# Layer 1's head of a two-layer transformer kernel in another order: maxima in a row, norms by square root and a Newton step, all of the second half rotated on GpSimd

## The chip, the cores and the metric

One Trainium2 chip, 8 cores in two dies of four. The program runs on all 8 cores; each core computes one of the 8 samples of the batch, and no core waits for another. The metric is the device time in microseconds of the slowest core.

## The reference, cut to what matters

Two transformer blocks follow each other on x of shape 8 x 512 x 512, float32. The change lies in the second one, between its modulation and its attention:

```python
def rmsnorm(x, w, eps=1e-6):
    v = jnp.mean(x * x, axis=-1, keepdims=True)
    return w * (x * jax.lax.rsqrt(v + eps))
h = modulate(rmsnorm(x, norm1_w), sh_msa, sc_msa)
qkv = (h @ qkv_w.T).reshape(B, N, 3, H, D)          # N = 512, H = 16 heads, D = 32
q, k, v = (qkv[:, :, 0], qkv[:, :, 1], qkv[:, :, 2])
q = rmsnorm(q, q_norm_w)                            # by head
k = rmsnorm(k, k_norm_w)
q_r, k_r = apply_rope3d(q[..., :30], k[..., :30], positions)
q = jnp.concatenate([q_r, q[..., 30:]], axis=-1)
k = jnp.concatenate([k_r, k[..., 30:]], axis=-1)
attn = softmax(einsum('bnhd,bmhd->bhnm', q, k) * D ** -0.5)
o = einsum('bhnm,bmhd->bnhd', attn, v)
```

The first block has the same parts without this norm and rotation, with a hidden layer of 2048. Both end with a hidden layer and an update of x.

## The kernel before, in words

All work of a core is a list of steps that `schedule()` writes out by hand; every engine walks the list and does its own part of each step, so the list is the order on each queue, SyncE's DMAs included. Semaphores with named keys tie the engines. float32 operands are split into a high and a low part, and a product is three passes (L640, L641, L644) per chunk of 128, 12 of 512 columns for a product of one tile. Weights come in pieces of 1 MB through three slots (`raw`): the piece three places later in `weight_pieces()` is loaded when a piece has been split (`split`: high part, L474, then low part, L486) or, for the modulation's pieces ("mod"), when TensorE has read it.

The last steps of layer 0 are `("a", 0, 15)` (product, activation on ScalarE L1045, its split on VectorE), then for each of four tiles of 128 rows `last` (the rest of the product), `update` (VectorE, L1257 and L1260), `stats` (square on ScalarE, inverse root on GpSimd), `apply` (ScalarE, L915) and `turn` (transposes, L744). Between them stand `mod_rows` for layer 1's three mod pieces, `mod_out` with three small operations on VectorE (L1115, L1118, L1121) and the modulation (`modulate`, ScalarE L985 and VectorE L1178). On GpSimd, `ones` sets two rows of the tile `keys` (L1290), which the scores need.

The head of layer 1 works in two halves of the heads (half 0: groups 0 and 1; half 1: groups 2 and 3), each in four tiles (half, t):

- `Q` is a tile's product of q and k; ScalarE copies it (L996) and squares it (`square`, L1002); VectorE sums the squares by head (`rms`, L1189); GpSimd takes the inverse root of the sums (`rms`, L1265 and a power at L1267); then `rope` scales and rotates the tile (L515 to L528), for half 0 and for tile (1, 0) on VectorE, for (1, 1) to (1, 3) on GpSimd.
- `qT` transposes q or k of a group of four heads (L783); ScalarE and VectorE split it (L992, L1183); `stack` brings it by DMA into the tiles `queries` and `keys`; `v` is a tile's product of v.
- `maximum(g, t)` is two times two passes (L806) into four banks, of which VectorE reads two at a time (L1202) to get the row maxima; `rows` turns them (L813, L1015, L1207) and brings them into `queries` by DMA.
- `scores` (L824) are then one pass for each head and tile of keys, ScalarE takes exp (L1025), and `values` and `sums` (L834, L842) follow. The loop over groups has the transposes of group 2 (`q(2)`, `k(2)`) behind the third tile's scores of group 0, and there the second half's tiles must have been rotated.

`occupy` gives TensorE transposes whose result nobody reads; `exp_table` has ScalarE load the table of exp ahead of use.

## Time and profile before

| | |
|---|---|
| median of 3 runs | 475.06 us (475.05 to 475.61) |
| the profiled execution, its time | 475.25 us |
| its span, first to last instruction of the slowest core (core 0) | 473.2 us |
| spans of the eight cores | 469.3 to 473.2 us |
| TensorE busy | 443.9 us, 94% of the span |
| VectorE, ScalarE, GpSimd busy | 279.4, 199.4, 119.9 us (59%, 42%, 25%) |
| mean granted TensorE clock, by core | 0.978 to 0.985 |
| chain that ended last, by engine | TensorE 64%, issue 15%, VectorE 5%, ScalarE 5%, GpSimd 4% |

Times in the views are microseconds from the start of the span of core 0. PE is TensorE, PEld its weight loads, DVE VectorE, ACT ScalarE, POOL GpSimd, SP SyncE. A row of the timeline has start, length, engine, line, operation, what is written and read, and in brackets how long the engine was idle before it and who ended that. Matmuls are pipelined, so the length of one is longer than the distance to the next. The granted clock is 1.00 at 2.4 GHz and 0.50 at 1.2 GHz.

### The profile page before, as it was taken

The page shows a single profiled execution, that of the slowest core. Times are in us where ns is not written, and L with a number is a line of the kernel's source. Part 1 is how long each engine was busy: PE and PEld are TensorE (multiplying, and loading weights), DVE is VectorE, ACT ScalarE, POOL GpSimd, SP SyncE. Part 2 cuts the span into 40 slices and gives each one's busy share as a digit, 9 for nine tenths or more (in the row PEclk, how much of TensorE's full clock was granted, in tenths as well). Part 3 has the DMA queues.
Part 4 walks back from the last instruction along what each step waited for, and adds up shares of the span by engine and source line. Part 5 has one row for each costly group of instructions (what it writes and reads, how often), then busy time and mean ns, then how long its engine had stood idle before and what let it go on. Part 6 is the DMA issues. An engine that isn't in the chain of part 4 may idle for free.

```text
span 473.2 us, 6136 instructions; the slowest of 8 cores (469.3 to 473.2 us)
## 1 busy us (share of the span) xinstructions
PE 443.9 (94%) x2258; PEld 294.0 (62%) x2258; DVE 279.4 (59%) x358; ACT 199.4 (42%) x326; POOL 119.9 (25%) x119
## 2 busy tenths in 40 slices
PE   1999999999999999999989898899999999999996
PEld 1676653333566888888668765334336578888874
DVE  3288745758468836444377778776664467424135
ACT  3271264577348233521563343545673755002110
POOL 6030032124135200200329688442531200000000
PEclk9999999999999999999989898879999999999999
DMA  8878922465236583222052054284522345200002
GB/s 195 255 225 255 206 95 57 101 138 179 89 55 214 97 280 112 90 89 90 7 193 89 1 134 98 47 214 122 103 91 90 113 165 180 75 1 0 1 0 89
DMA packets 31334, 54.86 MB, mean 116 GB/s; under 512 B 3701, under 2 KB 6005, under 8 KB 31306
## 3 DMA queue, kind: packets, MB, share of 16 engines
q1 hardware_dynamic: 30298, 54.40, 40.8%
q8 instruction: 18, 0.29, 0.3%
q10 hardware_dynamic: 1008, 0.08, 0.2%
q14 instruction: 10, 0.08, 0.1%
HBM read 40.71 MB, written 1.05 MB: 88 GB/s over the span
## 4 chain that ended last, share of the span: by engine, by line
PE 64%; issue 15%; DVE 5%; ACT 5%; POOL 4%; POOLq 3%; DMA 2%; DVEq 1%; SPq 0%; ACTq 0%
PE psum L640 9%; PE psum L644 9%; PE psum L641 9%; PE psum L834 6%; PE psum L824 5%; PE psum L842 5%; PE psum L806 4%; PE psum L672 3%; PE psum L674 3%; PE psum L673 3%; POOL sinv L1267 3%; DVE row_max L1202 2%; DMA raw<-in_mod 2%; ACT probs L1025 2%; POOLq L1266 1%
## 5 line engine op out<-in xcount | busy, mean ns | idle before, releaser
L1202 DVE TENSOR_REDUCE row_max<-psum 128x2 f32<-128x1024 f32 x64 | 75.1, 1216 | 21.0 <-PE psum L806 21.0
L1025 ACT ACTIVATE probs<-psum 128x512 f32<-128x512 f32 x128 | 66.1, 603 | 39.6 <-PE psum L824 39.6
L640 PE MATMUL psum<-h_high,w_high 128*128 128x512 f32 (+1 forms) x176 | 69.6, 396 | 1.0 <-ACT h_high L985 0.8
L641 PE MATMUL psum<-h_low,w_high 128*128 128x512 f32 (+1 forms) x168 | 65.5, 390 | 0.0
L644 PE MATMUL psum<-h_high,w_low 128*128 128x512 f32 (+1 forms) x168 | 65.5, 390 | 0.0
L672 PE MATMUL psum<-stacks,qk 128*128 128x512 f32 (+1 forms) x108 | 42.3, 392 | 0.2 <-DVE stacks L486 0.2
L674 PE MATMUL psum<-stacks,qk 128*128 128x512 f32 (+1 forms) x108 | 42.1, 390 | 0.0
L673 PE MATMUL psum<-stacks,qk 128*128 128x512 f32 (+1 forms) x108 | 42.1, 390 | 0.0
L824 PE MATMUL psum<-stacks 98*128 98x512 f32 x128 | 40.9, 440 | 0.3 <-DVE row_max L1202 0.2
L640 PEld LDWEIGHTS psum<-h_high,w_high 128*128 128x128 f32 (+1 forms) x176 | 32.8, 186 | 10.0 <-issue 2.4
L486 DVE TENSOR_TENSOR w_low<-raw,w_high 128x2048 fp32r<-128x2048 f32 (+1 forms) x15 | 34.7, 2316 | 5.9 <-ACT w_high L474 5.5
L824 PEld LDWEIGHTS psum<-stacks 98*128 98x128 f32 x128 | 22.5, 196 | 24.9 <-issue 14.8
L644 PEld LDWEIGHTS psum<-h_high,w_low 128*128 128x128 f32 (+1 forms) x168 | 31.2, 186 | 7.1
L641 PEld LDWEIGHTS psum<-h_low,w_high 128*128 128x128 f32 (+1 forms) x168 | 31.3, 186 | 6.7
L834 PE MATMUL psum<-probs,values 128*32 128x512 f32 x256 | 35.4, 626 | 0.0
L842 PE MATMUL psum<-probs,ones 128*32 128x512 f32 x256 | 34.1, 606 | 0.0
L1244 DVE TENSOR_TENSOR full<-psum,full 128x512 f32<-128x512 f32 (+1 forms) x11 | 7.6, 691 | 44.0 <-PE psum L644 44.0
L806 PE MATMUL psum<-qk 32*128 32x512 f32 x128 | 26.0, 520 | 6.7 <-DVE row_max L1202 3.7
L1048 ACT ACTIVATE full<-psum 128x512 f32<-128x512 f32 (+1 forms) x11 | 6.6, 599 | 57.1 <-PE psum L644 57.1
L640 PE MATMUL psum<-w_high,h_high 128*128 128x512 f32 x64 | 27.2, 425 | 2.3 <-ACT h_high L985 2.3
L1057 DVE CAST qk<-full 128x512 fp32r<-128x512 f32 (+1 forms) x27 | 13.1, 484 | 24.4 <-ACT full L1045 23.4
L1045 ACT ACTIVATE full<-psum,hid_bias 128x512 f32<-128x512 f32 x16 | 11.0, 689 | 38.6 <-PE psum L644 34.7
(154 smaller groups left out, 734.7 us busy)
## 6 DMA issues: line engine op xcount, KB each, us to landing
stacks<-qk SPq DMA_DIRECT2D x96, 128.0 KB, 2.4
raw<-in_mod SPq DMA_DIRECT2D x11, 1024.0 KB, 5.6
raw<-in_a SPq DMA_DIRECT2D x6, 1024.0 KB, 11.7
raw<-in_down SPq DMA_DIRECT2D x6, 1024.0 KB, 8.0
raw<-in_qk SPq DMA_DIRECT2D x3, 1024.0 KB, 10.4
raw<-in_v SPq DMA_DIRECT2D x2, 1024.0 KB, 8.3
raw<-in_proj SPq DMA_DIRECT2D x2, 1024.0 KB, 8.1
raw<-in_g SPq DMA_DIRECT2D x2, 1024.0 KB, 6.5
```

What stands on the lines that cost most here:

```text
L640: pe.matmul(target, sh, mh, start=(i == 0), stop=False)
L641: pe.matmul(target, *((sh, ml) if stage in (None, 2) else (sl, mh)), start=False, stop=False)
L644: mm = pe.matmul(target, *last, start=False, stop=(i == len(terms) - 1))
L672: pe.matmul(acc, hh, wh[0:w, c, :], start=first, stop=False)
L673: pe.matmul(acc, hh, wl[0:w, c, :], start=False, stop=False)
L674: return pe.matmul(acc, hl, wh[0:w, c, :], start=False, stop=final)
L806: mm = pe.matmul(bank[b + i], qk_high[rows, g, 0, qt * P:(qt + 1) * P], qk_high[rows, g, 1, :], start=True, stop=True)
L824: pe.matmul(bank[b], keys[0:AROWS, g % 2, h, kt * P:(kt + 1) * P], queries[0:AROWS, g % 2, h, :], start=True, stop=True).then_inc(*scored. ...
L834: mm = pe.matmul(bank[O_BANK][HD * h:HD * (h + 1), :], values[:, kt, dims], probs[:, kt % 2, h, :], start=(kt == 0), stop=(kt == TT - 1))
L842: mm = pe.matmul(bank[S_BANK][HD * h:HD * (h + 1), :], ones[:], probs[:, kt % 2, h, :], start=(kt == 0), stop=(kt == TT - 1))
L1025: act.activation(probs[:, kt % 2, h, :], bank[b], ACT.Exp, scale=SCALE).then_inc(*exped.post((l, g, kt, h)))
L1202: dve.tensor_reduce(row_max[:, g % 2, heads, qt], psum[:, b:b + 2, :], AX.X, ALU.max).then_inc(*max_read.post((l, g, qt, pair)))
```

## The change

The piece of v is loaded and split in layer 0 (after activation 15) instead of in layer 1's head, and the three mod pieces come after it. The rows of ones are brought by two DMAs of SyncE instead of GpSimd's memset. In the head, Q(1, 3) stands behind the maxima of the second tile; the maxima of group 0 stand in two pairs of tiles in a row, with the v products behind them; 4 occupying transposes stand for 14, and 7 more are gone. The inverse roots of the second half are made for two tiles at a time: ScalarE takes the square root (`root`), VectorE the reciprocal and one Newton step (`root_inverse`), and GpSimd no longer takes a power for them. All four tiles of the second half are rotated on GpSimd, (1, 0) and (1, 1) after `root_inverse(0)`, (1, 2) and (1, 3) after `root_inverse(1)`; VectorE rotates none in the loop. Constants, two tiles and three semaphores are added.

```diff
@@ weight_pieces @@
-    order += [("qk", 1, 1)] + mods(1, SHIFT_MSA, SCALE_MSA, GATE_MSA) + [("v", 1, 0)]
+    order += [("qk", 1, 1), ("v", 1, 0)] + mods(1, SHIFT_MSA, SCALE_MSA, GATE_MSA)
@@ schedule, head of layer 1 @@
-            s += [("ones",), ("gate_in", 3)] + [("high_part", ("v", 1, 0), c) for c in range(DC)]
+            s += [("ones",), ("gate_in", 3)]
...
-            s += Q(0, 0) + Q(0, 1) + [("rms", 0, 0), ("split", ("v", 1, 0), "parts", "dve")] + Q(0, 2)
+            s += Q(0, 0) + Q(0, 1) + [("rms", 0, 0)] + Q(0, 2)
...
-            s += [Q(1, t)[0] for t in range(1, TT)] + [("rope", 0, 3), ("rms", 1, 0), ("square", 1, 1)]
-            s += [("occupy", 14, 4), q(0), k(0), ("stack", l, 0), ("rms", 1, 1), ("square", 1, 2), v(0), maximum(0, 0), v(1), ("rms", 1, 2),
-                  ("square", 1, 3), maximum(0, 1), ("rms", 1, 3), v(2), maximum(0, 2), q(1), k(1), maximum(0, 3),
-                  ("exp_table", l)]
-            s += [v(3), ("rows", l, 0, next(ring)), ("stack", l, 1), maximum(1, 0), ("rope", 1, 1), ("rope", 1, 2),
-                  ("rope", 1, 3), ("occupy", 7, O_BANK), maximum(1, 1)]
+            s += [Q(1, 1)[0], Q(1, 2)[0], ("rope", 0, 3), ("rms", 1, 0), ("square", 1, 1)]
+            s += [("occupy", 4, O_BANK), q(0), k(0), ("stack", l, 0), ("rms", 1, 1), ("root", 0), ("square", 1, 2), v(0),
+                  maximum(0, 0), ("root_inverse", 0), maximum(0, 1), ("rope", 1, 0), ("rope", 1, 1)]
+            s += [Q(1, 3)[0], maximum(0, 2), maximum(0, 3), ("rms", 1, 2), ("square", 1, 3), v(1), ("rows", l, 0, next(ring)),
+                  q(1), k(1), ("stack", l, 1), ("rms", 1, 3), ("root", 1), v(2), maximum(1, 0), ("root_inverse", 1),
+                  ("exp_table", l), ("rope", 1, 2), ("rope", 1, 3), v(3), maximum(1, 1)]
...
-            pairs = {(0, 0): [pair(1, 2, 1)], (0, 1): [pair(1, 3, 1), ("rope", 1, 0)], (0, 2): [q(2), k(2)],
+            pairs = {(0, 0): [pair(1, 2, 1)], (0, 1): [pair(1, 3, 1)], (0, 2): [q(2), k(2)],
@@ schedule, splits in layer 0's products @@
-                      7: [("down", 0, 2)], 9: [("qk", 1, 0)], 11: [("down", 0, 3)], 13: [("qk", 1, 1)]}
+                      7: [("down", 0, 2)], 9: [("qk", 1, 0)], 11: [("down", 0, 3)], 13: [("qk", 1, 1)],
+                      15: [("v", 1, 0)]}
@@ build_program @@
-            return "pool" if half and t else "dve"
+            return "pool" if half else "dve"
@@ SyncE @@
+                elif kind == "ones":
+                    sp.wait_ge(*used(("down", 0, LAST[0] // 4)))
+                    r = AROWS - KROWS
+                    for i in range(2):
+                        sp.dma_start(keys[KROWS:AROWS, i, :, :].bitcast(F32).rearrange("p h (k n) -> p (h k) n", n=HD),
+                                     ones[0:r, :].unsqueeze(1).to_broadcast([r, GH * N // HD, HD])
+                                     ).then_inc(*ones_in.post(i))
@@ ScalarE @@
+                elif kind == "root":
+                    pair = step[1]
+                    act.wait_ge(*sum_ready.at((1, 2 * pair + 1)))
+                    act.activation(root[:, 2 * pair:2 * pair + 2, :], ssum[:, TT + 2 * pair:TT + 2 * pair + 2, :], ACT.Sqrt,
+                                   bias=eps[:]).then_inc(*root_ready.post(pair))
@@ VectorE @@
+                elif kind == "root_inverse":
+                    pair = step[1]
+                    i = slice(TT + 2 * pair, TT + 2 * pair + 2)
+                    guess, error = root[:, 2 * pair:2 * pair + 2, :], sinv[:, i, :]
+                    dve.wait_ge(*root_ready.at(pair))
+                    dve.reciprocal(guess, guess)
+                    dve.drain()
+                    dve.tensor_tensor(error, guess, guess, ALU.mult)
+                    dve.drain()
+                    dve.scalar_tensor_tensor(out=error, in0=ssum[:, i, :], scalar=EPS[1], in1=error,
+                                             op0=ALU.add, op1=ALU.mult)
+                    dve.drain()
+                    dve.tensor_scalar(error, error, -0.5, 1.5, ALU.mult, ALU.add)
+                    dve.drain()
+                    dve.tensor_tensor(sinv[:, i, :], guess, error, ALU.mult).then_inc(*root_inverted.post(pair))
@@ GpSimd @@
-                elif kind == "ones":
-                    pool.wait_ge(*used(("down", 0, LAST[0] // 4)))
-                    pool.drain()
-                    pool.memset(keys[KROWS:AROWS, :, :, :].bitcast(F32), 1.0)
-                    pool.drain().then_inc(*ones_set.post(1))
...
-                elif kind == "rms":
+                elif kind == "rms" and step[1] == 0:
...
-                    pool.wait_ge(*sum_ready.at((half, TT - 1)))
-                    pool.drain()
+                    pool.wait_ge(*root_inverted.at(t // 2))
```

What this does to the order on VectorE in the head, from the maxima of group 0 on. Before (`row_max` are the maxima, `qk` the low parts of transposed q and k, `ssum` the sums of squares):

```order
L1202 TENSOR_REDUCE row_max<-psum 128x2 [waits max_filled] x2
L1189 TENSOR_REDUCE ssum<-row 128x16 [waits squared]
L1202 TENSOR_REDUCE row_max<-psum 128x2 [waits max_filled] x2
L1189 TENSOR_REDUCE ssum<-row 128x16 [waits squared]
L1202 TENSOR_REDUCE row_max<-psum 128x2 [waits max_filled] x2
L1183 TENSOR_TENSOR qk<-psum,qk 128x512 [waits qk_high_done] x2
L1202 TENSOR_REDUCE row_max<-psum 128x2 [waits max_filled] x2
L1207 SCALAR_TENSOR_TENSOR max_low<-psum,max_high 16x128 [waits max_high_done]
L1202 TENSOR_REDUCE row_max<-psum 128x2 [waits max_filled] x8
L515 TENSOR_TENSOR raw<-raw,sinv 128x512 [waits inv_ready]
```

Now, at the same place:

```order
L1234 TENSOR_REDUCE row_max<-psum 128x2 [waits max_filled] x2
L1213 RECIPROCAL root<-root 128x32 [waits root_ready]
L1215 TENSOR_TENSOR sinv<-root 128x32
L1217 SCALAR_TENSOR_TENSOR sinv<-ssum,sinv 128x32
L1220 TENSOR_SCALAR sinv<-sinv 128x32
L1222 TENSOR_TENSOR sinv<-root,sinv 128x32
L1234 TENSOR_REDUCE row_max<-psum 128x2 [waits max_filled] x6
L1204 TENSOR_REDUCE ssum<-row 128x16 [waits squared]
L1239 SCALAR_TENSOR_TENSOR max_low<-psum,max_high 16x128 [waits max_high_done]
L1198 TENSOR_TENSOR qk<-psum,qk 128x512 [waits qk_high_done] x2
L1204 TENSOR_REDUCE ssum<-row 128x16 [waits squared]
L1234 TENSOR_REDUCE row_max<-psum 128x2 [waits max_filled] x2
```

The five operations of root_inverse come between the first tile's maxima and the next three tiles', a second time behind the last row shown, and the rotation (L515) is gone from this queue.

On GpSimd, the end of the second half's norms before, with the first of three rotated tiles:

```order
L1265 TENSOR_SCALAR sinv<-ssum 128x16 [waits sum_ready]
L1267 TENSOR_TENSOR sinv<-sinv,minus_half 128x16
L515 TENSOR_TENSOR raw<-raw,sinv 128x512 [waits sum_ready]
L521 TENSOR_TENSOR row<-raw,swap 128x256 x2
L525 TENSOR_TENSOR raw<-raw,turn 128x512
L528 TENSOR_TENSOR raw<-raw,row 128x512
L515 TENSOR_TENSOR raw<-raw,sinv 128x512 [waits sum_ready]
```

Now the first half's last norm stands there, and behind it the first of four rotated tiles:

```order
L1297 TENSOR_SCALAR sinv<-ssum 128x16 [waits sum_ready]
L1299 TENSOR_TENSOR sinv<-sinv,minus_half 128x16
L518 TENSOR_TENSOR raw<-raw,sinv 128x512 [waits root_inverted]
L524 TENSOR_TENSOR row<-raw,swap 128x256 x2
L528 TENSOR_TENSOR raw<-raw,turn 128x512
L531 TENSOR_TENSOR raw<-raw,row 128x512
L518 TENSOR_TENSOR raw<-raw,sinv 128x512 [waits root_inverted]
```

Four pairs of small operation and power have left this queue, and a tile waits for VectorE's root_inverse of its own pair instead of for all sums.

## Rows read from the trace of the kernel before

**Rows 1.** The chain of waits, at layer 1's first transposes: start us, us, what

```profile
268.09 1.94 PE psum L783 x8
```

**Rows 2.** Timeline, last products of layer 0: start us, us, engine line op out<-in, [idle before <-releaser]

```profile
209.57 0.69 ACT L1045 ACTIVATE full<-psum,hid_bias 128x512 f32<-128x512 f32 x1 [4.75 <-PE psum L644]
...
212.10 2.29 DVE L486 TENSOR_TENSOR w_low<-raw,w_high 128x2048 fp32r<-128x2048 f32 x1 [0.61 <-ACT w_high L474]
...
220.45 0.69 ACT L1045 ACTIVATE full<-psum,hid_bias 128x512 f32<-128x512 f32 x1 [4.75 <-PE psum L644]
...
223.42 0.69 DVE L1257 TENSOR_TENSOR probs<-psum,gate 128x512 f32<-128x512 f32 x1 [1.05 <-PE psum L674]
...
226.71 0.72 ACT L915 ACTIVATE probs<-x,rstd 128x512 f32<-128x512 f32 x1 [1.05 <-POOL rstd L1267]
...
228.67 0.60 PE L744 MATMUL psum<-ident,probs 128*128 128x128 f32 x4
```

**Rows 3.** Timeline, from layer 0 to layer 1, four engines

```profile
235.47 3.51 POOL L1290 MEMSET stacks<- 2x4096 f32 x1
...
236.32 1.07 PE L744 MATMUL psum<-ident,probs 128*128 128x128 f32 x8
...
236.74 2.26 DVE L1118 TENSOR_SCALAR modT<-modT 128x4 f32<-128x4 f32 x1
...
239.33 0.78 ACT L985 ACTIVATE probs<-psum,modT 128x512 f32<-128x512 f32 x1 [2.76 <-DVE modT L1121]
...
245.28 0.39 PE L640 MATMUL psum<-w_high,h_high 128*128 128x512 f32 x1
```

**Rows 4.** Timeline, the same place inside layer 1

```profile
374.51 1.07 PE L744 MATMUL psum<-ident,probs 128*128 128x128 f32 x8
...
374.93 0.17 DVE L1118 TENSOR_SCALAR modT<-modT 128x4 f32<-128x4 f32 x1
...
375.62 0.78 ACT L985 ACTIVATE probs<-psum,modT 128x512 f32<-128x512 f32 x1 [1.11 <-PE psum L744]
...
380.99 0.39 PE L640 MATMUL psum<-h_high,w_high 128*128 128x512 f32 x1
```

**Rows 5.** Tile sinv (min/median/max ns), then the timeline of layer 1's head

```profile
L1265 POOL TENSOR_SCALAR sinv<-ssum x8: 258/268/2242, 247.6 to 280.4; 128x16 f32<-128x16 f32 x8
...
264.32 1.69 PE L737 MATMUL psum<-ident 128*128 128x128 f32 x14
...
273.98 2.36 DVE L1202 TENSOR_REDUCE row_max<-psum 128x2 f32<-128x1024 f32 x2 [2.00 <-PE psum L806]
```

**Rows 6.** A table load (timeline); a reciprocal (groups: xcount | busy us, mean ns)

```profile
282.49 1.28 ACT L939 ACT_TABLE_LOAD   x1
...
L1219 DVE RECIPROCAL sum_inverse<-full 128x16 f32<-128x16 f32 x8 | 2.0, 254 | 0.7
```

**Rows 7.** Timeline of layer 1's head, GpSimd's rotations, then TensorE

```profile
283.93 1.05 POOL L515 TENSOR_TENSOR raw<-raw,sinv 128x512 f32<-128x512 f32 x1 [0.16 <-issue]
...
289.76 1.05 POOL L515 TENSOR_TENSOR raw<-raw,sinv 128x512 f32<-128x512 f32 x1 [0.16 <-issue]
...
290.68 1.34 PE L824 MATMUL psum<-stacks 98*128 98x512 f32 x4
...
303.79 1.09 PE L783 MATMUL psum<-ident,raw 128*128 128x128 f32 x8 [0.65 <-DVE raw L528]
```

**Rows 8.** Windows of 1 us: length, then busy us (count) of PE, PEld, DVE, ACT, POOL, granted clock, DMA share, GB/s

```profile
292.00:293.00 1.00, 0.51 (x5) 0.44 (x4) 0.36 (x1) 1.00 (x3) 0.86 (x2) 0.50 0.83 193
...
309.00:310.00 1.00, 1.00 (x12) 0.14 (x4) 1.00 (x2) 0.00 (x0) 1.00 (x1) 0.52 0.85 197
```

**Rows 9.** Cores: us from first to last instruction, mean granted TensorE clock

```profile
core 0: 473.2 us, clock 0.978
...
core 1: 470.2 us, clock 0.985
```

**Rows 10.** DMA issues of the page: count, KB each, median us to landing

```profile
raw<-in_a SPq DMA_DIRECT2D x6, 1024.0 KB, 11.7
```

More of the change, by code:

```diff
@@ L1275, in _ @@
                     pool.memset(minus_half[:], -0.5)
+                    pool.memset(eps[:], EPS[1])
                     pool.drain()
```

8 lines of the change are left out of this document (5 added, 3 removed).

## The prediction

> **What bounds the kernel now.** I read four views in this order. The table of engines says that TensorE is busy for 94% of the span, so a gain must take away one of its few waits or one of its slow stretches. The chain of waits then names the places: between 235 and 304 us it leaves TensorE several times, and the reader should see TensorE come back on the chain at 268.09, with the first transposes of q and k [rows 1], after a wait for VectorE's rotations; the transposes of group 2 waited for one too, as the fifth part tells. The timelines of the four engines give what each of them does there, and windows of 1 us give TensorE's clock. All times are of the slowest core's profiled execution.
>
> **First part: the v piece is split earlier.** Its high part is now ScalarE's and its low part VectorE's work right after the last activation of layer 0. An earlier piece shows the pattern: activation at 209.57, low part at 212.10, 2.29 long [rows 2]. The last activation is at 220.45, so the low part would run from 222.98 to 225.27, and the first update of x, at 223.42 now, is queued behind it: 225.2, 1.8 later. The norm chain behind that update moves with it, so the apply of 226.71 goes to 228.5 and ends at 229.2. TensorE reaches that tile's transposes at 228.67 and now has to wait: **+0.6** for everything behind them.
>
> **Second part: the rows of ones come by DMA.** GpSimd's memset ran 3.51 us from 235.47, and VectorE's L1118, four elements wide, took 2.26 us beside it [rows 3]; the same instruction inside layer 1, with GpSimd idle, took 0.17 [rows 4]. It stands before the modulation. Inside layer 1 the modulation starts 1.11 after the last eight transposes (375.62 - 374.51) and the second product 5.37 after the modulation [rows 4]; here these are 3.01 and 5.95, the latter with TensorE at its lower clock [rows 3]. With 0.6 of the first part the transposes start at 236.9, the modulation at 238.0, and the second product at 243.4 instead of 245.28: **-1.9**, the +0.6 included. The two new DMAs stand on SP's queue behind the loads of proj and g and need to land 45 us later only: nothing.
> This is the lock that the Trainium skill describes in "SBUF — State Buffer", section "SBUF: two separate sides": GpSimd and VectorE share a port pair, and the loser blocks for the whole instruction. By this rule the change also makes a danger of its own, told with the rivals.
>
> **Third part: VectorE's low part of v leaves the head.** Of GpSimd's eight small operations on the sums (L1265) the longest took 2.24 us, the first one, beside that low part, and the middle one 0.27 [rows 5]: 2.0 less. From there the chain is serial (sum, GpSimd's power, VectorE's rotation, next sum), four tiles long, and unchanged. Together the first transposes of q and k go from 268.09 to 264.2: **-3.9**. TensorE gets there no earlier than before: seven products take 19.04 us (245.28 to 264.32, where the occupying transposes begin [rows 3, 5]), 2.72 each, and with Q(1, 3) moved away and 4 occupying transposes for 14 it is idle from about 260.2, 4.0 us against about 2.1. That idle time costs nothing by itself; the clock fell there before and I let it fall again, for as long.
>
> **Fourth part: the new order up to the scores.** The first maxima are read at 273.98 [rows 5], now 270.1. One tile of maxima is 2.3 us of VectorE. root_inverse is a reciprocal (0.25 for half the width [rows 6]) and four operations like L1118's 0.17 [rows 4], with a drain of about 0.1 (estimate) between them: 1.35. So the tiles are read 270.1 to 272.4, root_inverse to 273.75, the second tile to 276.05. TensorE fills the second tile by 273.1 and makes Q(1, 3) in 2.7, fills again (two passes of 0.23) and is ready at 276.3: VectorE waits 0.25. Third tile to 278.6; the last pair of the fourth is filled at 279.1. From there TensorE has no wait: v(1), v(2), v(3) 8.2, the transposes of group 1 about 1.0 (as the row at 303.79 has [rows 7]), the row transpose 0.2 (estimate), two times 0.9 (four passes of 0.23) for the maxima: scores at 290.3, against 290.68 [rows 7]. **+3.5 of the 3.9 is given back here**: what used to be hidden behind each other (a v product beside the read of a tile) now stands in a row.
> The load of the square root's table is 1.28 us, as that for exp was [rows 6]. The first runs on ScalarE from about 266.7, before the sum that the root needs (268) is there: nothing. The root, 32 columns, about 0.2, is beside the first maxima. The load for exp now falls at 286.5 to 287.8 and the copy of v(3) needs ScalarE at 289.5: nothing; if both covers were gone, 2.6.
>
> **Fifth part: all four tiles on GpSimd.** The maxima of (1, 0) are filled at 286.1 and read by 288.5, root_inverse(1) ends at 289.9. One tile on GpSimd is 5.83 (283.93 to 289.76 [rows 7]), so (1, 2) and (1, 3) end at 301.6 and the transposes of group 2 start at 301.8. Now they start at 303.79, after 0.65 us of waiting for VectorE's tile [rows 7]: **-2.0**. For TensorE alone the bound is 303.14 less 0.4, 302.7, if the clock falls at 292 as it does now [rows 8]; it fell after TensorE had waited for VectorE's reads, and in the new order it works without a wait from 279 to 290, so I take the full clock and GpSimd as the later one. Behind 303.79 the change touches nothing: **the sum is -2.0**. The execution is 475.25 us, so 473.25; the median of the runs is 0.19 lower, so **473.1**.
>
> **The rivals.**
> *A. TensorE falls to its lower clock in the row of maxima, twice.* At 270 to 273 TensorE would work 1.3 of 3 us, and at 276.6 to 279 again little. The window from 292 has TensorE 0.51 busy and at 1.2 instead of 2.4 GHz, and so it goes on until 298 [rows 8]. What a low stretch costs: core 1 has a mean clock of 0.985 against core 0's 0.978 [rows 9], 2 x 0.007 x 472 = 6.6 us less at half speed, which is 3.3 us of dense work; the head's stretches are shorter, and I take half, 1.7. At Q(1, 3) VectorE then waits for it, and at v(1) and v(2) the path is TensorE's. Two give -2.0 + 2 x 1.7 = +1.4: **476.5, slower**. It decides as soon as a second stretch lies on TensorE's dense part. For it: the busy share there is as low as where the clock fell before. Against it: the two waits are short and a product stands between them. One stretch alone gives -0.3: 474.8, no difference that can be told.
> The Trainium skill, "TensorE: Matmul & The Clock Gate", section "HAM oscillation — how this bites in real kernels", has that gaps between bursts of matmuls throw the array back to the half clock and each return is paid again. It speaks against putting the maxima in a row.
> *B. The slow stretches behind the head vanish too.* On this core the clock is low at 309 as well [rows 8]. Core 1 lacks those 6.6 us, and its span is 3.0 shorter. If the cores that set the time lose such a stretch I take 1.5: -2.0 - 1.5, **471.6**. For it: where the clock falls depends on how the waits lie. Against it: nothing behind 303.79 is changed.
> *C. The change's order of pieces makes one late.* The last mod piece is loaded after v's split, at 225.3, and needed at about 235.0. Of the pieces of 1 MB those of a took longest, 11.7 in the middle [rows 10]: 237.0, +2.0, so that nothing is left: **475.1**. Against it: nothing else is on the queue then.
> *D. GpSimd's rotation (1, 1) still runs when root_inverse(1) comes.* Then each of its five operations may wait for one of GpSimd's, up to 1.3 (a quarter of 5.83 and less), as L1118 did [rows 3]: up to +6, I take +4.5, so -2.0 + 4.5: **477.6**. It decides if root_inverse(1) comes before 285.4 or the rotations end 3.4 later; both depend on root_inverse(0), so I give it little. And if all of the first three parts gave nothing, the head would be as before, less the tile on VectorE: that lies inside the range.
>
> **How the numbers follow.** My forecast has 0.50 (0.03 of it within 0.2%, about 0.95 us, which is what a measurement of this kernel can tell from no change), B 0.16, A with one stretch 0.17, A with two 0.10, C 0.03, D 0.04. Faster: 0.47 + 0.16 = 0.63. Same: 0.03 + 0.17 + 0.03 = 0.23. Slower: 0.14. The forecast's own bounds are -3.0 (TensorE and GpSimd both earlier, the drains at nothing) and -1.0 (302.7 by TensorE). The range goes from a little below B, 470.9, to 475.9, which takes in one stretch of A and C and leaves out two of A and D.
>
> **What would show it.** L1118's successor at 0.17 and the modulation 1.1 after the transposes; the first transposes of q about 3.9 earlier; the scores' start almost where it was; then the group-2 transposes waiting for GpSimd, not VectorE, and 2 us earlier. A clock of half speed at Q(1, 3) or v(1) would show A; a wait of TensorE for a mod piece C; a small VectorE operation of over 1 us beside GpSimd's rotation D. If the scores start later than before, the fourth part is wrong.

## The result, and the profile after

The changed kernel takes **477.52 us** (median of 14 executions), the kernel before 475.46 beside it: ratio 1.0037, 95% interval 1.0024 to 1.0049, so 1.8 us slower by the ratio where 2.0 faster was predicted. (The first four experiments ran on a chip on which most cores had a mean clock of 0.92 to 0.93 with every kernel; of those four only cores at 0.975 or more are read here, and all four kernels were run again on another chip.)

The cores of the profiled execution, 476.94 us long:

```profile
core: us from the first to the last instruction, mean granted TensorE clock
core 0: 472.9 us, clock 0.989
core 1: 474.7 us, clock 0.982
core 2: 475.2 us, clock 0.978
...
core 4: 469.5 us, clock 0.996
core 5: 474.4 us, clock 0.982
```

The reader should see that span and clock go together: 5.7 us between cores 2 and 4, where the cores before lay within 3.9. Over all its executions ten cores had 0.996 and spans of 468.7 in the mean, fifty-three had 0.982 and 474.1. The time is that of the slowest core, and every execution has cores at 0.982 or less.

**Core 4, with the least low clock.** It has one stretch at half speed, from 264.7 to 268.1, where the prediction had let it fall too. Its last activation of layer 0 starts at 220.50, where core 0 of the kernel before had it at 220.45 [rows 2], so its rows can be laid beside the working of the prediction as they stand. ScalarE, VectorE, TensorE and GpSimd of core 4 in the timeline (start us, us, engine line op, [idle before <-releaser]):

```profile
220.50 0.69 ACT L1060 ACTIVATE full<-psum,hid_bias 128x512 f32<-128x512 f32 x1 [4.75 <-PE psum L654]
...
237.79 0.17 DVE L1133 TENSOR_SCALAR modT<-modT 128x4 f32<-128x4 f32 x1
...
238.48 0.78 ACT L995 ACTIVATE probs<-psum,modT 128x512 f32<-128x512 f32 x1 [0.86 <-PE psum L754]
...
264.70 1.93 PE L793 MATMUL psum<-ident,probs 128*128 128x128 f32 x8 [3.02 <-DVE probs L531]
...
270.59 2.36 DVE L1234 TENSOR_REDUCE row_max<-psum 128x2 f32<-128x1024 f32 x2 [2.01 <-PE psum L816]
...
277.05 4.62 DVE L1234 TENSOR_REDUCE row_max<-psum 128x2 f32<-128x1024 f32 x4 [0.52 <-PE psum L816]
...
290.92 0.70 PE L834 MATMUL psum<-stacks 98*128 98x512 f32 x2 [0.34 <-ACT values L1022]
...
290.98 1.05 POOL L518 TENSOR_TENSOR raw<-raw,sinv 128x512 f32<-128x512 f32 x1 [5.28 <-DVE sinv L1222]
...
302.55 1.06 PE L793 MATMUL psum<-ident,raw 128*128 128x128 f32 x8 [0.16 <-issue]
```

L1133 is the L1118 of [rows 3]: 0.17 us now. The modulation was forecast for 238.0, the first transposes for 264.2, the first maxima for 270.1, the scores for 290.3, the transposes of group 2 for 301.8. Core 4 has all five within 0.8 us.

**Core 0, one of the seven with more of it.** Its last activation is at 221.10, 0.6 later, and its first transposes at 265.30 are 0.6 later too. Then it falls behind:

```profile
272.35 0.49 PE L816 MATMUL psum<-qk 32*128 32x512 f32 x2 [1.41 <-DVE row_max L1234]
273.48 0.49 PE L816 MATMUL psum<-qk 32*128 32x512 f32 x2 [0.64 <-DVE row_max L1234]
...
278.94 4.62 DVE L1234 TENSOR_REDUCE row_max<-psum 128x2 f32<-128x1024 f32 x4 [2.03 <-PE psum L816]
...
287.29 0.28 DVE L1239 SCALAR_TENSOR_TENSOR max_low<-psum,max_high 16x128 fp32r<-16x128 f32 x1 [3.14 <-ACT max_high L1030]
...
294.36 0.70 PE L834 MATMUL psum<-stacks 98*128 98x512 f32 x2 [0.34 <-ACT values L1022]
...
306.01 1.06 PE L793 MATMUL psum<-ident,raw 128*128 128x128 f32 x8 [0.16 <-issue]
```

Why, the windows of 1 us tell (columns as in [rows 8]), first of core 0, then of core 4:

```profile
275.00:276.00 1.00, 1.00 (x4) 0.80 (x3) 1.00 (x2) 0.00 (x0) 0.86 (x2) 0.53 0.86 201
276.00:277.00 1.00, 1.00 (x4) 0.71 (x4) 0.91 (x1) 0.00 (x0) 1.00 (x2) 0.50 0.89 199
277.00:278.00 1.00, 1.00 (x4) 0.62 (x2) 0.00 (x0) 0.00 (x0) 0.86 (x2) 0.50 0.02 4
...
282.00:283.00 1.00, 1.00 (x3) 0.81 (x4) 1.00 (x2) 0.00 (x0) 1.00 (x2) 0.50 0.00 0
```

```profile
275.00:276.00 1.00, 1.00 (x6) 0.79 (x5) 1.00 (x2) 0.00 (x0) 0.86 (x2) 1.00 0.85 195
276.00:277.00 1.00, 1.00 (x7) 0.51 (x5) 0.54 (x1) 0.38 (x1) 1.00 (x2) 1.00 0.36 80
...
282.00:283.00 1.00, 1.00 (x7) 0.74 (x6) 0.26 (x1) 0.63 (x1) 0.86 (x3) 1.00 0.00 0
```

On core 0 the granted clock is 0.50 (1.2 GHz) from 275 to past 278, which is Q(1, 3), and again from 281.9 to 285.3, which is v(1); three or four matmuls fall into a microsecond where core 4 has six or seven. Q(1, 3) takes 4.5 us from its first matmul to the next fill, on core 4 3.0; v(1) 4.5 against 2.9. VectorE waits 2.03 us for its third tile instead of 0.52, and 3.14 for the copy of the row transpose behind v(1) instead of 1.56. Ahead of each fall TensorE had waited for VectorE's maxima, 1.41 and 0.64 us. Such waits don't always bring the fall: core 4 has the same two ahead of Q(1, 3), and these ahead of v(1), and its clock stays at 1.00:

```profile
278.43 0.50 PE L816 MATMUL psum<-qk 32*128 32x512 f32 x2 [1.25 <-DVE row_max L1234]
...
279.56 0.50 PE L816 MATMUL psum<-qk 32*128 32x512 f32 x2 [0.62 <-DVE row_max L1234]
```

The scores are 3.4 us behind core 4's, 0.6 of which it had before. Other cores have longer stretches: the first exponential comes 70.93 us after the last activation on core 4, 73.7 to 75.3 on cores 0, 2, 3 and 6, 76.4 to 76.7 on cores 1, 5 and 7; 74.65 in the mean. The kernel before: 70.7 to 72.1, mean 71.27. (All times "after the last activation" below are such means over the eight cores of the profiled execution.)

The mean of 74.65 comes in two pieces. The first maxima are read at 50.43 (53.97 before), and from there to the first exponential it is 24.22 us (17.30 before), but 20.83 on core 4. Behind the first exponential the change gains: from there to the end of the span it is 178.6 us in the mean and 178.1 on seven cores, where the kernel before has 180.5, from 179.1 to 182.0.

### The profile page after: what moved, and what is told of

Its sections match the earlier page's. It is cut to its first block, busy times and chain, and to the rows that moved or that the text cites. A ratio compares the mean times of both kernels' runs of the same rounds, so it can differ in the third digit from the quotient of the medians.

```text
span 475.2 us, 6104 instructions; the slowest of 8 cores (469.5 to 475.2 us)
## 1 busy us (share of the span) xinstructions
PE 443.2 (93%) x2241; PEld 291.3 (61%) x2241; DVE 275.2 (58%) x363; ACT 201.1 (42%) x326; POOL 106.8 (22%) x116
## 4 chain that ended last, share of the span: by engine, by line
PE 65%; issue 16%; ACT 5%; DVE 5%; POOL 4%; DMA 2%; POOLq 1%; DVEq 1%; SPq 0%; ACTq 0%
PE psum L650 9%; PE psum L654 9%; PE psum L651 9%; PE psum L844 7%; PE psum L852 6%; PE psum L834 5%; PE psum L816 4%; PE psum L682 3%; PE psum L684 3%; PE psum L683 3%; DVE row_max L1234 3%; POOL sinv L1299 3%; ACT probs L1040 2%; DMA raw<-in_mod 2%; POOLq L1298 1%
```

## The experiments

Four theories. **Clock:** the low clock in the row of maxima costs what was lost. **Chain:** the new order would cost it at any clock. **VectorE:** the Newton steps stand on VectorE, which bounds the row. **Front:** the front parts give less than thought.

| kernel | time (before, same chip) | ratio, 95% interval | first maxima | first exponential | group 2 copied |
|---|---|---|---|---|---|
| before | | | 53.97 | 71.27 | 84.49 |
| ones alone (e3_again) | 472.44 (475.19) | 0.9928, 0.9905 to 0.9951 | 50.87 | 68.09 | 81.44 |
| early v alone (e5_again) | 472.05 (475.19) | 0.9936, 0.9918 to 0.9955 | 50.95 | 68.16 | 81.52 |
| both (e4_again) | 471.23 (475.62) | 0.9897, 0.9871 to 0.9923 | 48.49 | 65.98 | 79.36 |
| both + Newton (e11) | 471.07 (474.71) | 0.9920, 0.9896 to 0.9943 | 48.50 | 67.07 | 80.13 |
| both + Newton + GpSimd's four tiles (e7) | 473.20 (475.62) | 0.9961, 0.9938 to 0.9984 | 48.48 | 69.33 | 82.30 |
| the same, maxima in a row, Q(1, 3) early (e8) | 475.23 (475.62) | 0.9987, 0.9964 to 1.0009 | 48.49 | 70.92 | 84.07 |
| the change | 477.52 (475.46) | 1.0037, 1.0024 to 1.0049 | 50.43 | 74.65 | 86.76 |
| the change, v between the maxima (e9) | 474.41 (475.62) | 0.9978, 0.9960 to 0.9997 | 50.43 | 72.48 | 84.61 |
| the change, waits filled (e1_again) | 475.55 (474.71) | 1.0005, 0.9984 to 1.0026 | 50.55 | 71.37 | 84.65 |
| e8, waits filled (e16) | 473.04 (475.19) | 0.9941, 0.9920 to 0.9963 | 48.50 | 69.25 | 82.16 |
| both, waits filled (e13) | 469.07 (474.71) | 0.9868, 0.9845 to 0.9892 | 48.48 | 65.90 | 78.99 |
| both, 4 transposes for 14 (e14) | 469.63 (474.71) | 0.9888, 0.9864 to 0.9912 | 48.49 | 65.94 | 79.35 |
| e13 with 4 for 14 (e15) | 470.05 (475.19) | 0.9893, 0.9864 to 0.9923 | 48.50 | 65.73 | 78.99 |

Rows are to be compared by their ratio and by the last three columns, since the chips differ by a microsecond. These are us after the last activation, from one execution of each kernel: VectorE's first read of maxima, ScalarE's first exp, and ScalarE's first copy of the transposes of group 2, 0.7 behind their start.

### Filling the waits of the changed kernel

```
- maximum(0, 0), ("root_inverse", 0), maximum(0, 1)
+ maximum(0, 0), ("occupy", 10, 6), ("root_inverse", 0), ("max", l, 0, 1, 0), ("occupy", 5, 6), ("max", l, 0, 1, 1)
- maximum(0, 2), maximum(0, 3)
+ maximum(0, 2), ("occupy", 10, 4), ("max", l, 0, 3, 0), ("occupy", 5, 4), ("max", l, 0, 3, 1)
```

> The changed kernel, with transposes whose result nobody reads added on TensorE where it waits for VectorE in the row of maxima (10 after the maxima of tiles 0 and 2, 5 between the pairs of tiles 1 and 3). They add work and take away nothing. Theory 1 (the low granted clock is what costs: TensorE half idle in the row of maxima falls to 1.2 GHz, and Q(1, 3) and v(1) behind it then run at half pace): the granted clock stays at 1.000 from the first pair of maxima to v(1) on most cores, the first exponential comes 3 to 4 us earlier after the last activation of layer 0 than in the changed kernel (71 instead of 74.7), as on its core 4, and the time is about 473.0, at least 3 below the changed kernel's 477.2 on the same scale. Theory 2 (the order itself, one chain of TensorE and VectorE in lockstep, is what costs, at any clock): the first exponential stays at 74 to 75, the time at 477 or above, by up to 1 us since the transposes stand on the chain. Theory 3 (transposes don't hold the clock up): the low stretches stay where they are, and the time is 477 to 478; then the run doesn't tell 1 from 2.

On the first chip two cores of the profiled execution can be read: core 7 has the first exponential at 70.94 after the last activation, core 6 at 71.90; twenty such cores of all executions have a mean span of 470.6, where the change has 473.2. Again, on a chip at full clock:

> The changed kernel with the unread transposes in TensorE's waits between the maxima once more, on a chip whose cores all run at the full clock outside the low stretches. Theory 1 (the low clock costs the difference between the change's core 4, first exponential 70.9 after the last activation, and its other cores, 73.7 to 76.7): most cores have the exponential at 71 to 72, the time is 474 to 475, 2.5 to 3.5 below the change's 477.5 beside a kernel before of 475.5, ratio 0.997 to 1.000. Theory 2 (chain alone): ratio 1.003 or more, as the change.

The added transposes (L747) on core 0 in the timeline, then core 0 in windows of 1 us:

```profile
270.16 1.31 PE L747 MATMUL psum<-ident 128*128 128x128 f32 x10
```

```profile
270.00:271.00 1.00, 1.00 (x12) 0.84 (x9) 0.73 (x1) 0.43 (x1) 0.00 (x0) 1.00 0.88 199
271.00:272.00 1.00, 0.84 (x7) 0.45 (x5) 1.00 (x2) 0.00 (x0) 0.00 (x0) 1.00 0.88 197
...
274.00:275.00 1.00, 1.00 (x6) 0.80 (x5) 1.00 (x2) 0.00 (x0) 0.98 (x1) 1.00 0.94 209
...
280.00:281.00 1.00, 1.00 (x6) 0.81 (x5) 1.00 (x2) 0.00 (x0) 0.86 (x2) 1.00 0.00 0
```

No core has a low stretch between 272 and 290 any more; the first exponential is at 70.6 to 72.1 on all eight. Work that nobody reads, and that lies on the chain, makes the kernel faster by 0.9968 (1.0005 / 1.0037; one compares ratios of two chips, so the size is rough, but the exponential is 3.3 us earlier). The clock theory holds for the head. From the first maxima to the exponential it is now 20.81 in the mean, what core 4 of the change has (20.83). The stretch around the first transposes, at 262 to 270, where nothing was filled, is left on all eight cores. The time came out 0.6 us above what it expected: seven of eight cores now have a low stretch of 3.4 to 6.8 us at 292 to 301, in the loop, where only core 2 of the change had one.

### The front parts, alone and together

e3, rows of ones by DMA in the old kernel; e5, the early piece v, whose high parts and split also leave the head (lines not shown); e4, both:

```
e3: - pool.memset(keys[KROWS:AROWS, :, :, :].bitcast(F32), 1.0)
    + sp.dma_start(keys[KROWS:AROWS, i, :, :] ..., ones[0:r, :] ...)
e5: - order += [("qk", 1, 1)] + mods(1, ...) + [("v", 1, 0)]
    + order += [("qk", 1, 1), ("v", 1, 0)] + mods(1, ...)
    - 13: [("qk", 1, 1)]}
    + 13: [("qk", 1, 1)], 15: [("v", 1, 0)]}
```

> The kernel before, with the rows of ones of layer 1's keys written by two DMAs instead of GpSimd, and nothing else. Theory 1 (the first parts of the change work as predicted, and what is lost is lost in the row of maxima): the multiply of the shift and scale columns takes 0.2 instead of 2.26 us, the first modulation starts 2.1 to 2.5 us earlier after the last activation (16.6 instead of 18.9), nothing further on takes it back, and the time is 472.5 to 473. Theory 2 (the gain of the front is hidden or returned anyway, by the maxima's chain or GpSimd's high parts of the piece v, which start earlier and hold GpSimd): the first transposes of q and k move by less than 1 us and the time is 474.5 to 475.5.

> The kernel before with the piece v loaded before the modulation pieces and split after activation 15, and nothing else. The working of the prediction: +0.6 us ahead of the layer's end for the parts on VectorE in front of the first update, then VectorE without the 2.3 us of the low part in the head, 1.8 us gained at the first transposes of q and k: net -1.2, time 473.9. If the split stands on the path (the first update 1.8 us later is waited for) without freeing any: 475.7 or more. GpSimd still writes the rows of ones, now without the high parts behind them; if these were what held the first statistics of the head, the first transposes come 2 to 3 us earlier and the time is 472.5.

> The kernel before with the rows of ones by DMA and with the piece v loaded before the modulation pieces and split after activation 15, as in the change; the order of the head stays, VectorE's own reciprocals and the old division of the rotations too. Theory 1 (the front parts are worth 3.9 us at the first transposes of q and k and the loss lies in the new order of the maxima alone): first transposes of q and k at 45.3 to 46.5 after the last activation instead of 49.2, first exponential at 68 instead of 71.3, time 471 to 472: below both kernels. Theory 2 (the earlier products meet something late behind them that gives the time back, GpSimd's rotations of the second half or the copies of the maxima): first transposes as above, but the first exponential still at 71 and the time 474.5 or more.

On the first chip the cores at 0.975 or more have mean spans of 467.1 (e3), 468.8 (e5), 465.2 (e4) and 470.2 (before). On the second:

> The kernel before with the rows of ones by DMA alone, on a chip whose cores run at the full clock outside the low stretches. If the two front parts add up: about half of the 4.4 that both gave together, a time of 472 to 473.5 beside a kernel before of 475, first transposes of q and k at 46.5 to 47.5 after the last activation (49.2 before, 45.3 with both). If either part alone frees the same wait, both alone give nearly the whole: 470.5 to 471.5.

> The kernel before with the early piece v alone, on the same chip. If the parts add up: 472.5 to 474, by the prediction's own step a gain of 1.2 only (0.6 lost ahead of the layer's end, 1.8 won). If GpSimd's high parts of v were what delayed the head's first statistics: 470.5 to 472.

> The kernel before with the rows of ones by DMA and the early piece v once more, beside the others on this chip: 4.5 to 5.5 us below the kernel before (ratio 0.989 to 0.991), the undisturbed cores at 465.

In these lines the first transposes are timed by ScalarE's first copy of them, 1.1 behind their start. e3 puts the modulation at 16.98 after the last activation (18.89 before), so 1.9 earlier, and the first transposes at 46.47 (49.18). e5 has the modulation at 19.88, **1.0 later** and not 0.6, and the transposes at 47.75, net 1.4 earlier. Both: 17.98 and 45.29. At the modulation and the first transposes they add up (1.9 - 1.0 = 0.9; 2.7 + 1.4 = 4.1 for 3.9). At the first exponential they give 3.2, 3.1 and 5.3, more than at the transposes. The rest is the low stretch around the first transposes: from their start to the first maxima it is 5.9 us before and on six cores of e3, and 4.3 on the other two, in e5 and with both, where no core has that stretch. In the times e3 gives 3.4 us by the ratio, as expected, e5 3.0, more than twice the 1.2 that its expectation took from the prediction, and both 4.9. The old order loses nothing of them.

### Back to the old order, with all the rest of the change

```
- Q(1, 1), Q(1, 2), ..., ("occupy", 4, O_BANK), ..., maximum(0, 0), ("root_inverse", 0), maximum(0, 1), ..., Q(1, 3), ...
+ Q(1, 1), Q(1, 2), Q(1, 3), ..., ("occupy", 14, 4), ..., maximum(0, 0), ("root_inverse", 0), v(1), maximum(0, 1),
+ v(2), maximum(0, 2), ("root_inverse", 1), q(1), k(1), maximum(0, 3), v(3), ...
```

> The changed kernel with the order of the head put back to that of the kernel before: all four products Q(1, t) ahead of the first transposes, and v(1), v(2), q(1) and k(1) between the maxima. Rows of ones by DMA, the early piece v, the square root with the Newton step and GpSimd's four rotations stay. Theory 1 (the order of the maxima is the whole loss; by the clock or by the chain): first exponential 66 to 67 after the last activation instead of 74.7, and the fifth part of the change gains beside the kernel before with the first two parts: transposes of the third quarter (group 2) at 76 to 78 there, where that kernel has them at 79.1 waiting for VectorE's rotation. Time of an undisturbed core 464 where that kernel has 465.2, and 9 less than the change's 473.2. Theory 2 (GpSimd's rotations or the Newton step in VectorE's row cost time in any order): transposes of group 2 at 80 or later, the core at 466.5 or more.

The second theory held. 3.6 below the change by the ratios, but 3.0 above "both" (0.9897), and the exponential 3.4 later. Group 2 follows the first exponential by 13.0, against 13.4: nearly none of the fifth part's gain arrives. VectorE of core 2:

```profile
270.98 0.34 DVE L1213 RECIPROCAL root<-root 128x32 f32<-128x32 f32 x1
271.40 0.19 DVE L1215 TENSOR_TENSOR sinv<-root 128x32 f32<-128x32 f32 x1
...
278.01 0.34 DVE L1213 RECIPROCAL root<-root 128x32 f32<-128x32 f32 x1
278.43 0.76 DVE L1215 TENSOR_TENSOR sinv<-root 128x32 f32<-128x32 f32 x1
...
279.53 0.68 DVE L1220 TENSOR_SCALAR sinv<-sinv 128x32 f32<-128x32 f32 x1
280.28 0.75 DVE L1222 TENSOR_TENSOR sinv<-root,sinv 128x32 f32<-128x32 f32 x1
280.95 1.27 DVE L1198 TENSOR_TENSOR qk<-psum,qk 128x512 fp32r<-128x512 f32 x2
```

From 268.71 to 289.97 VectorE has one wait, 0.67 us ahead of 285.16, so what stands on it counts nearly in full. The second Newton step, beside GpSimd's rotation, takes 2.9 us instead of 1.3: three of its small operations end only after one of GpSimd's. The next run keeps the rotations off it:

```
- return "pool" if half else "dve"
+ return "pool" if half and t else "dve"
- pool.wait_ge(*root_inverted.at(t // 2))
+ pool.wait_ge(*root_inverted.at(1))
```

> The old order of the head with the rows of ones by DMA, the early piece v, and of the fifth part only ScalarE's square root and VectorE's Newton steps: the rotation of tile 0 of the second half stays on VectorE in the loop, GpSimd rotates the other three, and none before the second Newton step is done. Theory 1 (VectorE is the bound in the row of maxima, and a Newton step stands on it for what it takes; the second took 2.9 instead of 1.35 us where GpSimd rotates beside it): both Newton steps take 1.35 us, first exponential 2.7 us later than without them, 68.3 to 68.5 (65.7 without, 69.3 with GpSimd rotating); time 1 to 2 above the kernel with the front parts alone, 472.5 to 473.5 beside a kernel before of 475.6. Theory 2 (something else of the fifth part holds the scores, such as the loads of ScalarE's tables of 1.28 us): first exponential at 69 or later, with Newton steps of 1.35 us. Theory 3 (Newton steps are covered by waits of VectorE): 66 to 67.

Both steps take 1.3 us. The exponential is 1.1 later than without them, not 2.7: the first step falls partly into waits that VectorE had (0.44 and 0.47 us ahead of the second and third tile on core 0 of e4_again), which the expectation had left out. So at the exponential the Newton steps cost 1.1 and the rotations beside them another 2.3, together the 3.4 of e7. Of the 2.3, 1.6 are the longer second step. The rest comes behind the maxima: the clock falls 63.5 to 66.7 us after the last activation in e7, ahead of the scores, and on seven cores of e11 only at 66.6 to 67.9.

### Which step of the new order loses

e8 puts Q(1, 3) alone back; e9 puts v(1) and v(2) alone back between the maxima.

```
e8: - s += [Q(1, 1)[0], Q(1, 2)[0], ...]; s += [Q(1, 3)[0], maximum(0, 2), ...]
    + s += [Q(1, 1)[0], Q(1, 2)[0], Q(1, 3)[0], ...]; s += [maximum(0, 2), ...]
e9: - ("root_inverse", 0), maximum(0, 1), ..., Q(1, 3)[0], maximum(0, 2), maximum(0, 3), ...
    + ("root_inverse", 0), v(1), maximum(0, 1), ..., Q(1, 3)[0], maximum(0, 2), v(2), maximum(0, 3), ...
```

> The changed kernel with one product put back: Q(1, 3) ahead of the first transposes and not between the second and the third tile of the maxima; the maxima stay in a row. Theory 1 (clock): the product's 5.1 us move ahead of the row, where 1.7 us of them go into the wait for VectorE's rotations, and the row of maxima is left with no dense piece at all; a low stretch still opens in it, and v(1), the transposes and the fills behind it run at half pace: first exponential 72 to 74 with the low stretches at 268 to 286. Theory 2 (the chain: TensorE's product stands between maxima while VectorE waits 2 us, and nothing else is lost): VectorE's 2.0 us wait before the third tile goes, the first exponential comes 2 to 4 us earlier on cores at either clock.

> The changed kernel with v(1) and v(2) put back between the maxima (v(1) after the first tile, v(2) after the third), Q(1, 3) left where the change has it. So TensorE gets dense work in VectorE's time and nothing is taken away. Theory 1 (clock, the idle half of TensorE in the row): fewer low stretches between 262 and 290 than the change's two to three per core, first exponential at 70 to 72 after the last activation. Theory 2 (chain): v(1) and v(2) of 4.2 us each stand in TensorE's row before the next maxima and VectorE waits 2 us for each of them, which their later absence gives back: first exponential at 73 to 75 as in the change.

e8: 3.7 us better at the exponential, and 1.9 of it are there at the first maxima already (48.49 for 50.43). With Q(1, 3) ahead of the first transposes TensorE waits 1.2 us for them instead of 3.0, and no core has the low stretch around them, which all eight of the change have. That the change has 4 occupying transposes there instead of 14 is not the reason, since e8 has 4 too. Behind that VectorE reads without a wait, as the chain theory had it, and the low stretch in the row is there as well, as the clock theory had it, on all eight cores somewhere from 270 to 284, 6.8 to 10.2 us long. Core 0:

```profile
271.00:272.00 1.00, 0.40 (x2) 0.08 (x3) 1.00 (x2) 0.00 (x0) 0.00 (x0) 1.00 0.84 193
272.00:273.00 1.00, 0.56 (x2) 0.21 (x2) 0.71 (x4) 0.00 (x0) 0.00 (x0) 0.66 0.89 201
...
278.00:279.00 1.00, 1.00 (x3) 0.56 (x4) 1.00 (x2) 0.00 (x0) 1.00 (x2) 0.50 0.00 0
```

While TensorE idles the low clock costs nothing; at v(1) it does. e9 gains 2.2, so dense work helps although VectorE waits for it, but low stretches at 261 to 271 and 281 to 292 stay: it doesn't tell the theories apart. What is left of e8 with the clock held:

```
+ ("occupy", 5, ...) between the two pairs and ("occupy", 10, ...) behind each of the first three tiles, in e8
```

> The changed kernel with Q(1, 3) put back ahead of the first transposes and the unread transposes in every wait of the row of maxima (5 between pairs, 10 between tiles). It asks what the new order costs where the clock is held. Theory 1 (the loss of Q(1, 3)'s later place is the chain: 5.1 us of TensorE with VectorE waiting 2; and the 10.2 us low stretch of the run with Q(1, 3) early was another 3 to 5): first exponential at 66.5 to 68 after the last activation, time 472 to 473 beside a kernel before of 475, better than the change with either repair alone (475). Theory 2 (the maxima in a row cost by themselves what Q(1, 3) does not): first exponential at 70 to 71 with the clock held.

VectorE of core 0:

```profile
270.80 7.07 DVE L1235 TENSOR_REDUCE row_max<-psum 128x2 f32<-128x1024 f32 x6
...
280.36 0.28 DVE L1240 SCALAR_TENSOR_TENSOR max_low<-psum,max_high 16x128 fp32r<-16x128 f32 x1 [1.91 <-ACT max_high L1031]
...
283.76 2.36 DVE L1235 TENSOR_REDUCE row_max<-psum 128x2 f32<-128x1024 f32 x2 [1.04 <-PE psum L817]
```

The clock is 1.00 on every core up to 289, the exponential at 69.25 on all of them within 0.12 us, 1.7 better than e8, and 5.4 better than the change. It lies between the two expectations: v(1), q(1), k(1) and v(2) now stand behind the maxima, where VectorE waits 1.9 and 1.0 for them. The 2.1 that it has over e1_again are all there at the first maxima (48.50 for 50.55); from there to the exponential both take 20.8. So with the clock held it costs nothing that Q(1, 3) stands between the maxima; what its late place costs is the stretch around the first transposes. And the new order at a held clock is as good as the old one with the same parts (e7, 69.33, with its low clock ahead of the scores), and no better; it avoids the Newton step beside the rotation and pays with these waits.

### The version that beats both kernels

"Both" without Newton steps, new order or GpSimd's fourth tile has one low stretch left, behind TensorE's waits ahead of the scores. e13 fills them; e14 and e15 ask what the 14 transposes ahead of the first q and k do:

```
e13: - ("occupy", 7, O_BANK), maximum(1, 1)
     + ("occupy", 12, O_BANK), ("max", l, 1, 1, 0), ("occupy", 5, O_BANK), ("max", l, 1, 1, 1)
e14: - ("occupy", 14, 4)
     + ("occupy", 4, 4)
```

> The kernel before with the rows of ones by DMA and the early piece v, and with unread transposes in TensorE's waits of 0.8 and 0.6 us between the maxima of group 1 just ahead of the scores (12 instead of 7 ahead of the third pair, 5 ahead of the fourth). Theory 1 (a half idle TensorE at 282 to 287 is followed by the low stretch from 287 to 294): that stretch goes or moves on some cores, and the time is up to 2 us below the same kernel without them: 469 to 471 beside a kernel before of 475.6. Theory 2: the stretch stays, time 471 to 471.5.

> The kernel before with the rows of ones by DMA, the early piece v, and 4 instead of 14 unread transposes ahead of the first transposes of q and k, as the change has it. In the kernel with the 14 they end 0.6 us after VectorE's last rotation, so the transposes would start 0.3 to 0.6 us earlier, and all behind them with them: 470.7 beside a kernel before of 475.6 if the clock is the same; if the missing activity opens a low stretch at the first maxima, as the change has one at 262 to 271, 472 to 474.

> The front parts in the old order, the unread transposes in the waits ahead of the scores (12 and 5), and 4 instead of 14 ahead of the first transposes of q and k. If the 14 keep the clock up: a low stretch at 275 to 296 comes back on most cores as where only the 4 were changed, 469.5 beside a kernel before of 475. If they do nothing: 468.5 to 469, the level of the kernel with the 14, or 0.3 below it.

```profile
core 0: 464.2 us, clock 1.000
core 1: 462.6 us, clock 0.996
core 2: 464.1 us, clock 1.000
core 3: 464.1 us, clock 1.000
...
core 6: 465.5 us, clock 0.989
```

The low stretch between 280 and 298, which every core of e4_again has, is left on core 6 and, shorter, on core 4 of e13; cores 1 and 7 have one of 3.4 us at 275 and 298, and four cores have the clock at 1.000 in the mean of their span. By the ratios e13 is 6.3 us below the kernel before and some 8 below the change. Whether it also beats e4_again (0.9897, 0.9871 to 0.9923) the intervals leave open; that its cores have the higher clock, 0.996 against 0.989 in the mean of all, is plain. In e14 the first transposes start no earlier, against its expectation. e14 and e15 can't be told from e4_again and e13: the 14 transposes do nothing that these runs show.

## Why the prediction was wrong

**First part**, 0.6 late: it cost 1.0. The queue behind the split was read rightly (the update 4.74 after the last activation on core 0 instead of 2.97, so 1.8 later), but GpSimd's small operation on the norm (L1297) now takes 0.61 beside VectorE where its next three take 0.22.

**Second part**, -1.9 with that: L1133 takes 0.17, the modulation starts 1.1 after the last transposes of the norm, 17.98 instead of 18.89 after the last activation. The second product starts 23.35 after it on core 0 instead of 24.83: 1.5 for 1.9. From the modulation to the second product it is 5.37, as forecast, and the low stretch at 240 to 246 that all eight cores had there is gone. Right in mechanism, mis-sized by the first part's 0.4.

**Third part**, -3.9 at the first transposes: 3.9 in the mean. Right. It let the clock fall there again "for as long". On five cores it did; on cores 1, 5 and 7 the stretch is 6.8 us instead of 3.4, which costs them 1.2 at the first maxima. And with Q(1, 3) left ahead no core has the stretch (e8, e16), and the first maxima come 1.9 earlier in the mean: a gain of the front parts that the new order gives away, and that this part did not see.

**Fourth part** is the step that failed. It put Q(1, 3) at 2.7 us and v(1) to v(3) at 8.2, all at the full clock, and the fifth part says why: "in the new order it works without a wait from 279 to 290, so I take the full clock". For Q(1, 3), ahead of 279, there is no reason at all. Where the full clock holds, on core 4, the rest of the part holds with it, to 0.6 us at the scores (290.92 for 290.3), its estimated terms too: root_inverse takes 1.3 for 1.35. On the other seven cores the clock falls at Q(1, 3) and at v(1), behind TensorE's waits in the row of maxima, so that on core 0 these two take 4.5 us each. The waits follow from the part's own times, as rival A counts them. Two such stretches of some 3.4 us cost core 0 2.8 us at the first exponential, 1.4 each, close to the 1.7 put down for rival A; on cores 1, 5 and 7, with 6.8 us at half speed at the first of them and 6.8 around the first transposes, it is 5.5 to 5.7. So rival A was the outcome, with its price for a short stretch about right and too little chance at 0.10. That its 476.5 lies near the measured time is in part luck: on four cores the stretch at Q(1, 3) was twice as long, and the gain of rival B stands against it. The reason given against A, that the waits are short and a product stands between them, fell: core 0 shows the stretches there, and e1_again shows them gone once those waits are filled.
The Trainium skill, "TensorE: Matmul & The Clock Gate", section "HAM oscillation — how this bites in real kernels", as the prediction cites it, has that the half clock comes back after gaps between bursts of matmuls and is paid each time. The runs agree, with short waits for VectorE (1.41 and 0.64 us on core 0) where that page's example waits for DMA: 3.3 us at the exponential between the change and e1_again.

The same part also saw that 3.5 of the 3.9 are given back at the full clock (core 4: 70.93, against 71.37 on that core before; 20.8 from the first maxima instead of 17.3), but took it as the price of an order that the fifth part needs. The old order keeps it: 65.98.

**Fifth part**, -2.0: the transposes of group 2 follow GpSimd's last rotation (302.29 on core 4) and no wait for VectorE, and the distance of the copies from the first exponential falls from 13.3 to 11.8 on core 4, 1.5 (in the mean 1.1, since core 2 has a low stretch there). Right in mechanism. But it needs Newton steps on the engine that bounds the row; in the old order they and GpSimd beside them cost 3.4 at the exponential. That is rival D's lock, with 1.6 us, at a place where the change itself doesn't have it: there root_inverse(1) took 1.3.

**Rival B** came as well, on seven of eight cores. Before, all eight cores had a low stretch of 6.8 to 10.2 us between 290 and 300, and four of them one more at 309 or 327; in the change only core 2 has any there, at 297 and 311. That, with the fifth part, is the 1.9 us that the change gains behind the first exponential, and why 3.4 us at the exponential are only 1.8 in the time. **Rival C** did not come: TensorE's products on the mod pieces (L700, from 233.62 on core 0) wait for no DMA. **Rival D** did not either: root_inverse(1) starts at 289.50 on core 4, when GpSimd's second rotation is done (285.7).

What stays open: why one core of eight keeps its clock in the row with the same program and nearly the same waits. The position of the stretches against the start of the span differs from core to core, but no run here varied it on purpose.

## What to carry to other kernels

Where a new order lets TensorE wait again and again, don't give it the full clock behind those waits: the price falls on the dense piece that follows, not where the engine idles. An order that serializes two engines pays twice, once for the cover lost and once for the clock. Where VectorE has few waits left, a small operation moved onto it costs what they don't cover, and more where GpSimd works beside it. Apply the parts of a change one by one, since here two parts gave 4.9 us and three others took back 6.6. And idle time of an engine that seems free can be paid behind it: with Q(1, 3) moved away TensorE waited 3.0 us for the first transposes instead of 1.2, and the half speed that followed cost 1.9.

## What the runs showed of the hardware

- Transposes that nobody reads (some 0.12 us apart) in waits of 0.6 to 1.4 us kept the granted clock at 1.00 on all eight cores from 272 to 290 (e1_again), where it had fallen to 0.50 on seven in the change, and on all eight up to 289 in e16. The Trainium skill, "TensorE: Matmul & The Clock Gate", section "Part 4: PE-mode transpose", has that transposes don't bring the full clock since they don't count as busy in the same way; read as a rule for holding it too, these fillers would have done nothing, and the measurement decides: here they held a clock that was full. Whether they could raise a low one no run here shows.
- Where the clock is low differs from core to core of one execution, though the program is the same: 70.93 to 76.65 us at the first exponential.
- 128x32 operations of VectorE that take 0.19 us alone took 0.68 to 0.76 beside GpSimd's rotation, three of the four in e7's second Newton step; the fourth kept its 0.19.
- ScalarE's load of a table takes 1.28 us. On core 4 of the change the root starts 0.06 behind its load, 0.04 after the sum that it needs, and the load for exp ends 1.5 ahead of the copy of v(3): both were hidden.
